# One program for slot preparation, layer norm, features and lookups of a graph attention and mixture-of-experts kernel, with inputs laid out in large pieces

## The chip, the cores and the metric

One core of one Trainium2 chip. The metric is the device time of one launch in microseconds (us), as the median of several runs. Input arrays are laid out on the host before the launch, and that is no part of the time.

## The reference, cut to what matters

3750 nodes with 256 values, 60000 edges sorted by target, 8 relations, 4 heads of 64 values.

```python
feat_all = jnp.einsum('ni,rhid->rnhd', layernorm(x), conv_weights)
el = sum(feat_all[edge_type, src] * attn_l[edge_type]); er = sum(feat_all[edge_type, dst] * attn_r[edge_type])
e = leaky_relu(el + er, 0.2)
alpha = softmax of e over the edges with one target
x = x + segment_sum(alpha * feat_src, dst) + h_bias
# then, for each node, two of eight experts, chosen by a router
x = x + tokens + sum over e: combine[:, e] * (gelu(tokens @ w1[e] + b1[e]) @ w2[e] + b2[e])   # tokens = layernorm(x)
```

## The kernel before, in words

The kernel consists of three programs (`nc.Block`), one after the other. At the end of each block the engines meet: none begins the next block before all have ended the last. Nodes are cut into 30 tiles of 128 (NW), edges into 528 slots of 128 edges (SLOTS), so that every slot lies within one tile of targets, its window. DVE is VectorE, ACT is ScalarE, PE is TensorE, POOL is GpSimd and SP is SyncE.

**First block.** SP loads targets and the whole of `x`, ACT stores the edges as an edge table in HBM and loads the weights `wsb` in 16 transfers of 256-byte pieces. DVE counts how many targets lie below each tile (L406, 29 times), takes the moments of `x` (L415, L418), works out the tile and the window of each slot (L425 to L455), folds the attention vectors into the weights (L465, L467) and, from the gathered edges, makes the indices, break tables, row summaries and flags of the slots (L511 to L560). ACT normalizes tiles (L311) and copies them turned into `xnT` (L317), and PE turns them and multiplies them by the folded vectors, which gives the logits `lts` of the nodes (L369). POOL adds the bias to `x` in one instruction (L279). Last, DVE splits the target logits into three bf16 parts `er3` (L563 to L568).

**Second block.** For each node tile PE forms the features: 128 nodes by 8 x 256 values, in four groups `c` of 512 columns, each with two fp32 matmuls (L603). ACT copies each group out of one of four PSUM banks (L660) and stores the tile into `node_rows` in HBM (L664). Between tiles PE looks up the target logits of 16 slots with matmuls of a bf16 selector `sel` and `er3` of the window (L621). `sel` is made by DVE (L694) from targets that SP spreads over the partitions (L673). DVE then masks the three parts by relation (L710, L717) and adds them up (L725), eight slots at a time. The 16 slots have a place of their own in `pse` (four banks), so that PE fills one half while DVE empties the other. There are 33 groups of 16 slots for 30 tiles. In the listing a register holds the window; PE computes it before each pair of lookups. When all features are in HBM, POOL gathers the rows of the first 24 slots into `G_first` (L644).

**Third block.** 22 chunks of 24 slots: softmax over segments, weighted sums, and windows with the experts. The diff doesn't touch it.

Of the kernel before, what the change touches and what calls it, by code (L numbers as in the profile page):

```python
# [24 lines left out]
ALU = mybir.AluOpType  # L25
# [3 lines left out]
P = 128  # L29
# [22 lines left out]
def gnn_moe(nc, x, src, dst, etype, conv_w, attn_l, attn_r, h_bias, router_w, w1, b1, w2, b2, out):  # L52
    N, D = x.shape
    E = src.shape[0]
    R, H, _, HD = conv_w.shape
# [8 lines left out]
    TF = E // P  # L64
    TREST = E - TF * P
# [19 lines left out]
    NCONST = 11 + CP2  # L85

    edges = nc.dram_tensor("edge_tiles", [T + 1, 3 * P], I32, kind="Internal").ap()
# [6 lines left out]
    col = lambda a: a.rearrange("(a d) -> a d", a=1)  # L94

    with ExitStack() as ctx:
# [13 lines left out]
        etyp = sb("etyp", [P, SB * P], F32)  # L110
# [24 lines left out]
        st1 = ExitStack()  # L135
        with st1:
            xn = sb("xn", [P, 6, D], F32, st1)
            xnT = sb("xnT", [P, KD, NP + P], F32, st1)
            wsb = sb("wsb", [P, KD, R, D], F32, st1)
            wa = sb("wa", [P, KD, 2, RH], F32, st1)  # L140
            lts = sb("lts", [P, NW, 2, RH], F32, st1)
            er3 = sb("er3", [P, NW, 3, RH], BF16, st1)
            with ExitStack() as c1:
                xt = sb("xt", [P, NW, D], F32, c1)
                keys = sb("keys", [P, SB, P], F32, c1)
                brk = sb("brk", [P, SB, P + 1], F32, c1)
                summ = sb("summ", [P, SB, 4], F32, c1)
                rows = sb("rows", [1, 4, SB * P], F32, c1)
                dlb16 = sb("dlb16", [P, SB, P], BF16, c1)
                crow = sb("crow", [1, 4, NC], F32, c1)  # L150
                winrow = sb("winrow", [1, SB * P], F32, c1)
                newp = sb("newp", [1, PAIRS], F32, c1)
                nprod = sb("nprod", [1, PAIRS], F32, c1)
                pow2 = sb("pow2", [1, CP2], F32, c1)
                dst_i = sb("dst_i", [CP, E // CP], I32, c1)
                dst_w = sb("dst_w", [CP, E // CP], BF16, c1)
                cmp = sb("cmp", [CP, 4, E // CP], BF16, c1)
                cnt = sb("cnt", [CP, NW - 1], F32, c1)
                ones = sb("ones", [P, P], F32, c1)
                sti = sb("sti", [P, 4, NW + 1], I32, c1)  # L160
                stf = sb("stf", [P, 6, NW + 1], F32, c1)
                slot_id = sb("slot_id", [P, SB, 1], F32, c1)
                ge = sb("ge", [P, SB, NW - 1], F32, c1)
                ged = sb("ged", [P, SB, NW - 1], F32, c1)
                win = sb("win", [P, SB], F32, c1)
                tile_f = sb("tile_f", [P, SB], F32, c1)
                tile_i = sb("tile_i", [P, SB], I32, c1)
                wtmp = er_all[:, :, :].rearrange("p s h -> p (s h)")[:, 0:R * D]

                space = G_first[:, :, :].rearrange("p s x -> p (s x)")  # L170
                att = space[:, 0:R * D]
                padr = sb("padr", [2, 3 * P], I32, c1)
                eg = sb("eg", [P, SB, 3 * P], I32, c1)
                ert = eg[:, :, :].rearrange("p k e -> p (k e)").bitcast(F32)\
                    .rearrange("p (n t c) -> p n t c", n=2, t=NW)
                ef, ix = [space[:, R * D + n * SB * 3 * P:R * D + (n + 1) * SB * 3 * P]
                          .rearrange("p (k n e) -> p k n e", k=SB, n=3) for n in range(2)]
                stat = sb("stat", [P, NW, 6], F32, c1)
                mv = sb("mv", [P, NW, 2], F32, c1)
                rstd = sb("rstd", [P, NW], F32, c1)  # L180
                std = sb("std", [P, NW], F32, c1)
                shift = sb("shift", [P, NW], F32, c1)
                hb = sb("hb", [P, D], F32, c1)
                psc = pb("psc", c1)
                pst = [pb(f"pst{i}", c1) for i in range(4)]
                psl = [pb(f"psl{i}", c1) for i in range(2)]
                psx = pb("psx", c1)

                s_const = sem("constants_ready")
                s_ident = sem("identity_ready")  # L190
                s_dst = sem("dst_loaded")
                s_x = sem("x_loaded")
                s_w = sem("weights_loaded")
                s_att = sem("attention_loaded")
                s_pad = sem("pad_rows_ready")
                s_et = sem("edge_tiles_stored")
                s_dv = sem("vector_steps_1")
                s_cnt = sem("counts_ready")
                s_cntp = sem("counts_summed")
                s_tile = sem("slot_tiles_ready")  # L200
                s_eg = sem("slot_edges_gathered")
                s_ix = sem("slot_indices_ready")
                s_tp = sem("transposes_done_1")
                s_te = sem("transposes_copied_1")
                s_var = sem("variance_ready")
                s_std = sem("std_ready")
                s_xn = sem("xn_ready")
                s_wa = sem("attention_folded")
                s_lt = sem("logits_done")
                s_le = sem("logits_copied")  # L210
                s_ls = sem("logit_tables_stored")
                s_rstd = sem("inverse_std_ready")
                s_wl = sem("source_vectors_folded")
                s_hb = sem("bias_loaded")
                s_wr = sem("slot_windows_turned")
                s_br = sem("segment_breaks_ready")
                s_sm = sem("row_summaries_ready")
                s_cr = sem("crossing_rows_ready")

                with nc.Block() as block:  # L220
                    @block.sync
                    def _(eng):
                        eng.dma_start(dst_i[:, :], dst.rearrange("(p f) -> p f", p=CP)).then_inc(s_dst, 16)
                        eng.wait_ge(s_const, 1)
                        eng.dma_start(xt[:, 0:FULL, :],
                                      x[0:FULL * P, :].rearrange("(t p) f -> p t f", p=P)).then_inc(s_x, 16)
                        eng.dma_start(xt[0:REST, FULL, :], x[FULL * P:N, :]).then_inc(s_x, 16)
                        eng.dma_start(hb[:, :], h_bias.partition_broadcast(P)).then_inc(s_hb, 16)
                        for n, a in enumerate((attn_l, attn_r)):
                            if n:  # L230
                                eng.wait_ge(s_wl, 1)
                            eng.dma_start(att, a.rearrange("r h d -> (r h d)").partition_broadcast(P))\
                               .then_inc(s_att, 16)

                        eng.wait_ge(s_br, 1)
                        eng.dma_start(dloc_rows.rearrange("(k s) e -> s k e", s=P), dlb16[:, :, :]).then_inc(s_ls, 16)
                        eng.dma_start(brk_rows.rearrange("(k s) e -> s k e", s=P), brk[:, :, :]).then_inc(s_ls, 16)
                        eng.wait_ge(s_ls, 32)
                        for h in range(H):
                            eng.dma_start(brkt[h * C:(h + 1) * C, :, :],  # L240
                                          brk_rows[0:SLOTS, :].rearrange("(c s) e -> s c e", s=C)).then_inc(s_ls, 16)
                        eng.wait_ge(s_xn, NW + 1)
                        eng.dma_start(xh.rearrange("(t p) f -> p t f", p=P), xt[:, :, :]).then_inc(s_ls, 16)
                        eng.wait_ge(s_ls, 16 * (3 + H))

                    @block.gpsimd
                    def _(eng):
                        eng.memset(xt[:, FULL, :], 0.0).then_inc(s_const, 1)
                        eng.memset(ident[:, :], 0.0).then_inc(s_const, 1)
                        eng.memset(zero16[:, :], 0.0).then_inc(s_const, 1)  # L250
                        eng.memset(zero_i[:, :], 0).then_inc(s_const, 1)
                        eng.memset(zrow[:, :], 0.0).then_inc(s_const, 1)
# [9 lines left out]
                        for n in range(CP2):  # L262
                            eng.memset(pow2[:, n:n + 1], float(2 ** n)).then_inc(s_const, 1)
# [1194 lines left out]
```

## Time and profile before

| | us |
|---|---|
| median of 3 runs | 1338.31 (1333.67 to 1341.77) |
| profiled execution, its own time | 1333.11 |
| its span, first to last instruction | 1331.3 |
| PE busy / DVE busy / ACT busy / POOL busy | 1116.9 / 953.5 / 607.8 / 594.9 |

Busy time counts an instruction from its start to its end. Matmuls overlap, so a busy PE need not be at its peak. The idle time of an engine is put down to what it waited for last.

### The profile page before, as it was taken

The numbers are of one execution on the slowest core, as the hardware profiler recorded it, in microseconds if no ns is written. First come the engines' busy times: TensorE is split into PE (matmuls) and PEld (weight loads), VectorE is DVE, ScalarE is ACT, GpSimd is POOL, SyncE is SP. The second block draws the span as 40 slices with busy tenths as digits, with TensorE's granted clock in tenths as the row PEclk, the third lists the DMA queues.
The fourth block names the chain that finished last, engine by engine and source line by source line (L and its number), as shares of the span: only waits on it lengthen the run. The fifth ranks groups of instructions, "written<-read, shape, count | busy, mean of one in ns | idle before, by whom it ended". The sixth has DMA issues, their size and how long they took to land.

```text
span 1331.3 us, 26785 instructions
## 1 busy us (share of the span) xinstructions
PE 1116.9 (84%) x5811; PEld 812.6 (61%) x5812; DVE 953.5 (72%) x2713; ACT 607.8 (46%) x1867; POOL 594.9 (45%) x613
## 2 busy tenths in 40 slices
PE   0676999999605588899888999999889899999998
PEld 0263444444203366777677777777777777888887
DVE  8984887888844477677677677777777777566664
ACT  0732333333103355554554555555555555655554
POOL 0240000000367777777777777777777730000000
PEclk9997999999756799899999999999999999999999
DMA  7127545555455334334333343333334460000000
GB/s 243 62 43 239 226 201 203 224 194 215 160 155 168 98 102 108 102 105 109 104 105 105 104 108 105 101 107 104 107 102 109 101 57 9 14 16 16 16 16 6
DMA packets 73488, 148.62 MB, mean 112 GB/s; under 512 B 24121, under 2 KB 47810, under 8 KB 69298
## 3 DMA queue, kind: packets, MB, share of 16 engines
q0 software_dynamic: 25664, 71.30, 20.9%
q1 hardware_dynamic: 33415, 41.65, 9.8%
q10 hardware_dynamic: 14315, 34.77, 6.6%
q14 instruction: 79, 0.65, 0.2%
q8 instruction: 15, 0.25, 0.1%
HBM read 107.46 MB, written 40.94 MB: 111 GB/s over the span
## 4 chain that ended last, share of the span: by engine, by line
PE 32%; DVE 17%; issue 13%; POOL 4%; ACT 2%; DVEq 2%; ACTq 0%; DMA 0%; POOLq 0%
PE psh L1050 14%; PE py L999 8%; PE ph L986 6%; POOL G_second L870 2%; POOL G_third L870 2%; DVE rq L1337 1%; DVE xo L1295 1%; DVE rs L1339 1%; DVE rq L1338 1%; DVE xn L1341 1%; PE psW L1020 1%; ACT G_first L1150 1%; DVE xo L1303 1%; DVE xr L1322 1%; DVE xr L1318 1%
## 5 line engine op out<-in xcount | busy, mean ns | idle before, releaser
L999 PE MATMUL py<-w2s,hT 128*128 128x256 f32 x992 | 261.2, 386 | 14.2 <-ACT hT L1118 14.1
L986 PE MATMUL ph<-hacc,w1s 128*128 (+1 forms) x1984 | 262.0, 278 | 0.0
L986 PEld LDWEIGHTS ph<-hacc,w1s 128*128 128x128 f32 x1984 | 246.6, 191 | 20.9 <-issue 10.3
L1118 ACT ACTIVATE hT<-ph,b1s 128x128 f32<-128x128 f32 x496 | 150.4, 359 | 197.8 <-PE ph L986 197.8
L603 PE MATMUL psf<-wsb,stg 128*128 128x512 f32 x480 | 215.7, 603 | 10.7 <-ACT stg L650 10.7
L1295 DVE SCALAR_TENSOR_TENSOR xo<-py,comb,xo 128x256 f32 (+1 forms) x248 | 119.8, 483 | 121.6 <-PE py L999 79.5
L870 POOL DMA_INDIRECT G_first<-node_rows,ir x168 | 178.1, 1060 | 49.1 <-issue 46.0
L870 POOL DMA_INDIRECT G_second<-node_rows,ir x168 | 176.9, 1053 | 49.3 <-issue 46.3
L870 POOL DMA_INDIRECT G_third<-node_rows,ir x168 | 176.3, 1049 | 49.1 <-issue 47.1
L999 PEld LDWEIGHTS py<-w2s,hT 128*128 128x128 f32 x992 | 169.3, 191 | 33.8 <-ACT hT L1118 19.4
L603 PEld LDWEIGHTS psf<-wsb,stg 128*128 128x128 f32 x480 | 89.9, 192 | 112.9 <-issue 101.6
L644 POOL DMA_INDIRECT G_first<-node_rows,ir x24 | 23.6, 984 | 244.1 <-DMA node_rows<-fsb 237.1
L1050 PE MATMUL psh<-G_first,OH 128*128 128x260 f32 x384 | 108.4, 433 | 8.0 <-issue 6.1
L725 DVE TENSOR_REDUCE er_all<-tprod 128x768 f32 x66 | 101.4, 1536 | 8.9
L660 ACT COPY fsb<-psf 128x512 f32<-128x512 f32 x120 | 66.1, 589 | 65.6 <-PE psf L603 65.6
L1050 PEld LDWEIGHTS psh<-G_first,OH 128*128 128x128 f32 x384 | 77.9, 213 | 29.1 <-issue 15.6
L1050 PE MATMUL psh<-G_third,OH 128*128 128x260 f32 x336 | 87.9, 406 | 6.2 <-issue 5.6
L1050 PE MATMUL psh<-G_second,OH 128*128 128x260 f32 x336 | 87.6, 406 | 6.6 <-issue 4.5
L717 DVE TENSOR_TENSOR tprod<-pse,tmask 128x768 f32<-128x768 f32 x66 | 63.2, 957 | 37.8 <-PE pse L621 33.4
L1268 DVE TENSOR_TENSOR OH<-iota_f,dloc 128x512 f32<-128x512 f32 x132 | 86.4, 681 | 0.1
L1050 PEld LDWEIGHTS psh<-G_second,OH 128*128 128x128 f32 x336 | 62.2, 197 | 23.0 <-issue 13.3
L1050 PEld LDWEIGHTS psh<-G_third,OH 128*128 128x128 f32 x336 | 62.1, 196 | 22.4 <-issue 12.2
(264 smaller groups left out, 1457.7 us busy)
## 6 DMA issues: line engine op xcount, KB each, us to landing
node_rows<-fsb ACTq DMA_DIRECT2D x30, 1040.0 KB, 4.6
dlb<-slot_targets SPq DMA_DIRECT2D x34, 512.0 KB, 3.8
residual_rows<-xt SPq DMA_DIRECT2D x1, 3840.0 KB
xin<-residual_rows SPq DMA_DIRECT2D x30, 128.0 KB, 3.1
xt<-in_x_dram SPq DMA_DIRECT2D x1, 3712.0 KB
out_dram<-xo SPq DMA_DIRECT2D x29, 128.0 KB
G_first<-node_rows,ir POOLq DMA_INDIRECT x192
G_second<-node_rows,ir POOLq DMA_INDIRECT x168
```

The costliest lines, as they stand in the source:

```text
L603: mm = eng.matmul(psf[c][:, :], stg[:, b, k, :], wsb[:, k, 2 * c:2 * c + 2, :].rearrange("p r d -> p (r d)"), start=(k == 0), stop=(k == K ...
L644: eng.indirect_dma_start(G_first[:, j, :], None, feat_rows, bass.IndirectOffsetOnAxis(ap=ir2[:, j // HALF, j % HALF:j % HALF + 1], axis=0) ...
L660: eng.copy(fsb[:, b, 2 * c:2 * c + 2, 0:D], psf[c][:, :].rearrange("p (r d) -> p r d", r=2)).then_inc(s_fa, 1)
L717: eng.tensor_tensor(tprod[:, :, :, :], pse[:, half * EH * P:(half + 1) * EH * P] .rearrange("p (s x) -> p s x", s=EH)[:, :, 0:3 * RH] .rea ...
L725: eng.tensor_reduce(er_all[:, bass.ds(g * EH, EH), :], tprod[:, :, :, :].rearrange("p s m h -> p s h m"), AX, ALU.add).then_inc(s_ev, 1)
L870: eng.indirect_dma_start(G[q // 2][:, q % 2 * HALF + j, :], None, feat_rows, bass.IndirectOffsetOnAxis(ap=ir2[:, q, j:j + 1], axis=0))\
L986: mm = eng.matmul(ph[e % 2][:, hh * P:(hh + 1) * P], w1s[:, k, e, hh * P:(hh + 1) * P], hacc[:, bass.ds(r, 1), k * P:(k + 1) * P] .rearran ...
L999: mm = eng.matmul(py[e % 2][:, 0:D], hT[:, e % 2, hh, :], w2s[:, hh, e, :], start=(hh == 0), stop=(hh == KD - 1))
L1050: eng.matmul(bank_of(at), OH[:, j, :], G[b][:, j, :], start=False, stop=False)\
L1118: eng.activation(hT[:, e % 2, hh, :], ph[e % 2][:, hh * P:(hh + 1) * P], ACT.Gelu, bias=b1s[:, e, hh:hh + 1]).then_inc(s_ge, 1)
L1268: eng.tensor_tensor(OH[:, 4 * q:4 * q + 4, :], iota_f[:, :].unsqueeze(1).to_broadcast([P, 4, P]), dloc[:, bass.ds(c * C + 4 * q, 4)].unsqu ...
L1295: eng.scalar_tensor_tensor(acc, py[e % 2][:, 0:D], comb[:, bass.ds(r, 1), e], acc, ALU.mult, ALU.add).then_inc(s_ya, 1)
```

## The change

The first two blocks become one, without loops, and with another order of work. The host lays out `x` with 3840 rows, the edge table, and the weights as partition x row x 2048, so that one transfer of the weights has pieces of 2 KB.

- `x` is loaded, normalized and stored in five groups of six tiles, through a buffer `xt` of 12 tiles. A group is loaded when the group two before it has been given the bias by POOL and stored.
- Feature tile t = 0 begins when the first tiles are turned. Turning of later tiles, their logits and their normalization stand between the groups `c` of earlier tiles. Features have three PSUM banks in place of four, turning has two of four, and logits share one.
- DVE does the preparation of the slots beside the features of tiles 0 to 13. PE turns the slot tables at tile 12 and the row summaries at tile 13.
- Lookups stand behind the groups of tiles 14 to 29, some eight slots behind each. `pse` has two banks, so it holds eight slots. The layout of `er3` is window, column, part, and DVE first adds up the three parts (from PSUM), then masks and adds over relations for 16 slots together.

```diff
+        XR = 12
+        XG = 6
+        TR = 20
+        GROUPS = NW // XG
+        NQ = SLOTS // 8
+        first_turn, later = 12, 14
...
+            er3 = sb("er3", [P, NW, RH, 3], BF16, c1)
+            psf = [pb(f"psf{i}", c2) for i in range(3)]
+            pse = pb("pse", c2, (P, 1024))
...
+            def lookups_at(t, c):
+                if t < later:
+                    return range(0)
+                k, n = (t - later) * 4 + c, (NW - later) * 4
+                return range(NQ * k // n, NQ * (k + 1) // n)
...
+                    for g in range(GROUPS):
+                        eng.wait_ge(s_xh, g + 1)
+                        eng.dma_start(xh[g * XG * P:(g + 1) * XG * P, :].rearrange("(t p) f -> p t f", p=P),
+                                      xt[:, g % 2 * XG:(g % 2 + 1) * XG, :]).then_inc(s_xs, 16)
+                        if g + 2 < GROUPS:
+                            eng.wait_ge(s_xs, 16 * (g + 1))
+                            load_x(g + 2)
...
+                    def lookups(g):
+                        n = g // 2
+                        if g % 2 == 0:
+                            fresh[0] = eng.value_load(new_in_group[0:1, n:n + 1], min_val=0, max_val=255)
+                            eng.wait_ge(s_st, n + 1)
+                        if g == 0:
+                            eng.wait_ge(s_tv, 2 * SB)
+                        else:
+                            eng.wait_ge(s_ev, g)
+                        for q in range(4):
+                            eng.reg_add(wreg, wreg, (fresh[0] >> (g % 2 * 4 + q)) & 1)
+                            w = eng.snap(wreg, min_val=0, max_val=NW - 1)
+                            for s in range(2 * q, 2 * q + 2):
+                                mm = eng.matmul(pse[:, s * P:s * P + 3 * RH],
+                                                sel[:, n % 2, (g % 2 * 8 + s) * P:(g % 2 * 8 + s + 1) * P],
+                                                er3[:, bass.ds(w, 1), :, :].rearrange("p a c m -> p (a c m)"),
+                                                start=True, stop=True)
+                        mm.then_inc(s_eu, 1)
...
+                        for c in range(4):
+                            for u in nth(turned_at(t), c):
+                                turn(u)
+                            for u in nth(logits_at(t), c):
+                                logits(u)
+                            features(t, c)
+                            for g in lookups_at(t, c):
+                                lookups(g)
...
+                    eng.wait_ge(s_le, NW)
...
+                    for n in range(NEG):
+                        if n + 1 < NEG:
+                            selectors(n + 1)
+                        do.put(eng.tensor_tensor(tmask[:, :, :],
+                                                 iota_f[:, 0:R].unsqueeze(1).to_broadcast([P, EG, R]),
+                                                 etyp[:, n * EG:(n + 1) * EG].unsqueeze(2).to_broadcast([P, EG, R]),
+                                                 ALU.is_equal))
+                        for half in range(2):
+                            g = 2 * n + half
+                            eng.wait_ge(s_eu, g + 1)
+                            eng.tensor_reduce(found[:, half * 8:half * 8 + 8, :],
+                                              pse[:, :].rearrange("p (s x) -> p s x", s=8)[:, :, 0:3 * RH]
+                                              .rearrange("p s (c m) -> p s c m", m=3), AX, ALU.add).then_inc(s_ev, 1)
+                        eng.wait_ge(s_ev, 2 * n + 2)
                         do.sync()
+                        do(eng.tensor_tensor(found[:, :, :].rearrange("p s (h r) -> p s h r", h=H),
+                                             found[:, :, :].rearrange("p s (h r) -> p s h r", h=H),
+                                             tmask[:, :, :].unsqueeze(2).to_broadcast([P, EG, H, R]), ALU.mult))
+                        do(eng.tensor_reduce(er_all[:, n * EG:(n + 1) * EG, :],
+                                             found[:, :, :].rearrange("p s (h r) -> p s h r", h=H), AX, ALU.add))
```

## Rows read from the trace of the kernel before

**Rows 1.** Busy time by stretch: us, then PE, PEld, DVE, ACT, POOL; PEclk, DMA share, GB/s.
```profile
0.00:110.00 110.00, 51.16 (x224) 36.03 (x225) 96.01 (x215) 36.90 (x113) 26.32 (x36) 0.99 0.46 136
110.00:120.40 10.40, 5.47 (x7) 2.38 (x8) 0.75 (x1) 1.42 (x4) 0.45 (x3) 0.50 0.66 214
120.40:346.40 226.00, 225.90 (x955) 109.64 (x953) 180.78 (x206) 79.30 (x177) 0.00 (x0) 1.00 0.53 207
346.40:385.70 39.30, 7.95 (x48) 3.13 (x48) 23.18 (x26) 0.00 (x0) 23.63 (x25) 0.53 0.39 118
385.70:1331.30 945.60, 826.39 (x4579) 661.42 (x4579) 652.76 (x2266) 490.15 (x1573) 544.48 (x550) 0.96 0.33 84
```

**Rows 2.** Timeline where the second block begins: start, duration, engine, line, operation.
```profile
108.56 1.16 DVE L568 TENSOR_TENSOR er<-eg 128x960 bf16<-128x960 f32 x1
...
114.92 9.41 PE L603 MATMUL psf<-wsb,stg 128*128 128x512 f32 x15 [10.72 <-ACT stg L650]
...
121.37 0.59 ACT L660 COPY fsb<-psf 128x512 f32<-128x512 f32 x1 [2.04 <-PE psf L603]
123.08 0.59 ACT L660 COPY fsb<-psf 128x512 f32<-128x512 f32 x1 [1.13 <-PE psf L603]
```

**Rows 3.** Timeline from the last store of features to the third block.
```profile
346.41 0.34 ACTq L664 DMA_DIRECT2D node_rows<-fsb  x1
...
351.94 1.17 POOL L644 DMA_INDIRECT G_first<-node_rows,ir  x1 [237.10 <-DMA node_rows<-fsb]
...
385.69 0.11 POOL L853 MEMSET comb<- 128x8 f32 x1 [3.13 <-POOLq L591]
```

**Rows 4.** Groups by line, 120 to 345 us: busy us, mean ns, idle before.
```profile
L725 DVE TENSOR_REDUCE er_all<-tprod 128x768 f32 x58 | 89.3, 1540 | 7.8
...
L717 DVE TENSOR_TENSOR tprod<-pse,tmask 128x768 f32<-128x768 f32 x58 | 55.5, 957 | 36.0 <-PE pse L621 32.4
...
L694 DVE TENSOR_SCALAR sel<-dlb,iota_p 128x2048 bf16<-128x2048 bf16 x30 | 22.3, 743 | 1.8 <-DMA dlb<-slot_targets 1.8
```

**Rows 5.** Timeline: lookups without a wait, then after a wait for DVE.
```profile
345.46 0.84 PE L621 MATMUL pse<-er,sel 128*128 x16
...
347.10 1.51 DVE L725 TENSOR_REDUCE er_all<-tprod 128x768 f32 x1
...
348.96 1.34 PE L621 MATMUL pse<-er,sel 128*128 x8 [2.66 <-DVE er_all L725]
```

**Rows 6.** Groups of DVE by line and shape.
```profile
L1268 DVE TENSOR_TENSOR OH<-iota_f,dloc 128x512 f32<-128x512 f32 x132 | 86.4, 681 | 0.1
...
L534 DVE TENSOR_REDUCE summ<-keys 128x5 f32<-128x640 f32 x1 | 0.8, 818 | 0.0
```

**Rows 7.** Stretch 4 to 8 us: busy by engine, PEclk, DMA share, GB/s.
```profile
4.00:8.00 4.00, 0.00 (x0) 0.00 (x0) 3.86 (x12) 0.00 (x0) 0.00 (x0) 1.00 1.07 365
```

**Rows 8.** Timeline of DVE: the moments of 30 tiles, first step.
```profile
23.32 9.89 DVE L415 BATCH_NORM_STATS2 stat<-xt 128x6 f32<-128x256 f32 x30
```

**Rows 9.** Timeline of ACT copying logits of node tiles, with one copy between the two.
```profile
97.77 0.21 ACT L321 COPY lts<-psl 128x64 f32<-128x64 f32 x1 [0.36 <-PE psl L369]
...
98.79 0.21 ACT L321 COPY lts<-psl 128x64 f32<-128x64 f32 x1 [0.36 <-PE psl L369]
```

**Rows 10.** Timeline of DVE: first and last step of the flags, first of `er3`.
```profile
96.68 0.06 DVE L544 MEMSET flag<- 1x4 f32 x1 [5.20 <-ACT rows L335]
...
101.53 1.24 DVE L558 TENSOR_SCALAR flag<-flag 1x2112 f32<-1x2112 f32 x1
...
104.59 0.66 DVE L563 CAST er<-lts 128x960 bf16<-128x960 f32 x1
```

**Rows 11.** Timeline of POOL's bias addition and DVE's cast beside it.
```profile
63.86 16.45 POOL L279 TENSOR_TENSOR xt<-xt,hb 128x7680 f32<-128x7680 f32 x1 [14.36 <-ACT xn L311]
...
65.91 15.42 DVE L511 CAST G_first<-eg 128x1920 f32<-128x1920 int32 x1
```

**Rows 12.** PE busy time in 5 us of the third block; PEclk, DMA share, GB/s.
```profile
520.00:525.00 5.00, 3.07 (x14) 1.00 0.59 157
```

More of the change, by code:

```diff
@@ L49, in sync, with gnn_moe @@
         self.eng.wait_ge(self.sem, self.n)
[L52 to L55, printed above, removed]
+def gnn_moe(nc, x, edges, dst, conv_w, attn_l, attn_r, h_bias, router_w, w1, b1, w2, b2, out):
+    N, D = out.shape
+    E = dst.shape[0]
+    R, H, HD = attn_l.shape
     RH = R * H
@@ new lines, in _ @@
+                    moments(0)
+                    eng.wait_ge(s_dst, 16)
+                    do(eng.tensor_scalar(dst_i[:, :], dst_i[:, :], -1, N - 1, ALU.mult, ALU.add))
+                    do(eng.tensor_scalar(dst_i[:, :], dst_i[:, :], 7, None, ALU.arith_shift_right))
+                    do(eng.tensor_copy(dst_w[:, :], dst_i[:, :]))
+                    inverse(0)
+                    counts(1, 12)
+                    for c in range(4):
+                        eng.wait_ge(s_w[c], 16)
+                    fold(0, 0)
@@ new lines, in _ @@
+                    fold(0, 1)
+                    eng.engine_nop().then_inc(s_wa, 1)
+                    moments(1)
+                    fold(1, 0)
+                    inverse(1)
+                    fold(1, 1)
+                    eng.engine_nop().then_inc(s_wa, 1)
+                    counts(12, NW)
+                    eng.engine_nop().then_inc(s_cnt, 1)
+                    moments(2)
+                    inverse(2)
+                    moments(3)
+                    inverse(3)
+                    eng.wait_ge(s_cntp, 1)
@@ new lines, in _ @@
+                    moments(4)
+                    inverse(4)
+                    eng.wait_ge(s_wr, 1)
+                    do(eng.tensor_copy(winrow[:, :], pse[0:1, 0:SB * P]))
+                    do(eng.tensor_scalar(winrow[:, :], winrow[:, :], 1.0 / P, None, ALU.mult))
+                    do.put(eng.memset(newp[:, 0:1], 0.0))
+                    do(eng.tensor_tensor(newp[:, 1:PAIRS], winrow[:, 2:2 * PAIRS:2], winrow[:, 0:2 * PAIRS - 2:2],
+                                         ALU.subtract))
@@ L1429, in _, with _laid_out @@
                     eng.wait_ge(s_ya, (NW + 1) * (X + 1) + 2)
-_INS = ['x', 'src', 'dst', 'edge_type_8', 'L0_gnn_conv_weights', 'L0_gnn_attn_l', 'L0_gnn_attn_r', 'L0_gnn_h_bias',
+_INS = ['x', 'edge_tiles', 'dst', 'L0_gnn_conv_weights', 'L0_gnn_attn_l', 'L0_gnn_attn_r', 'L0_gnn_h_bias',
         'L0_ffn_router_w', 'L0_ffn_w1', 'L0_ffn_b1', 'L0_ffn_w2', 'L0_ffn_b2']
-_TURNED = ('x', 'src', 'dst', 'edge_type_8')
 _OUTS = [((3750, 256), 'float32')]
+def _laid_out(inputs, np):
+    a = {n: np.asarray(v) for n, v in inputs.items()}
+    x, dst = a['x'][::-1], a['dst'][::-1]
+    nodes, edges = x.shape[0], dst.shape[0]
+    tiles = -(-edges // P)
+    table = np.zeros((tiles + 1, 3, P), np.int32)
+    for n, (row, pad) in enumerate(((a['src'][::-1], 0), (a['edge_type_8'][::-1], 0), (dst, nodes))):
+        flat = np.full((tiles + 1) * P, pad, np.int32)
+        flat[:edges] = row
+        table[:, n, :] = flat.reshape(tiles + 1, P)
+    rows = np.zeros((-(-nodes // P) * P, x.shape[1]), np.float32)
+    rows[:nodes] = x
+    r, h, d, hd = a['L0_gnn_conv_weights'].shape
+    a['x'] = rows
+    a['dst'] = dst
+    a['edge_tiles'] = table.reshape(tiles + 1, 3 * P)
+    a['L0_gnn_conv_weights'] = a['L0_gnn_conv_weights'].reshape(r, h, d // P, P, hd).transpose(3, 2, 0, 1, 4)\
+        .reshape(P, d // P, r, h * hd)
+    return {n: np.ascontiguousarray(a[n]) for n in _INS}
 def kernel(**inputs):
@@ L1445 @@
     arrays, args = {}, []
[L1446 to L1448 removed]
+    for name, a in _laid_out(inputs, _np).items():
         arrays[f"in_{name}_dram"] = a
```

1019 lines of the change are left out of this document (483 added, 536 removed).

## The prediction

> **What bounds the kernel now.** I read first the busy time by stretch, cut where the blocks meet [rows 1]. The first block (to 110 us) has DVE busy for 96 of 110 us and PE for 51: preparation is a chain on DVE. In the second block PE is busy for 225.9 of 226 us: features set the pace. From 346 to 386 us PE is all but idle, since POOL gathers. The third block, 945.6 us, isn't touched. So all that can change is when POOL's first gather begins, 351.94 us now [rows 3]. After it come 24 gathers, and the third block begins at 385.69: 33.75 us that stay, because each gather waits for all features.
>
> Then the timelines at the joints. The first feature matmul starts at 114.92, 5 us after DVE's last step of the first block ended [rows 2]. One group `c` is two matmuls, and ACT's copies follow each other by 123.08 - 121.37 = 1.71 us; a tile is 6.84 us. [...] Of the last store, 5.53 us pass until POOL gathers [rows 3].
>
> **The sum, up to tile 14.** Features no longer wait for the first block. `x` comes in a first transfer of 0.79 MB: 2.2 us at 365 GB/s [rows 7], plus the latency, say it is there at 5 us. Moments of six tiles are 6 x 0.33 us [rows 8] and as much again for aggregation, root, DVE's target steps in between and the inverse; then normalize, turn, copy. I take 12 us for the first feature matmul (9 to 16). The weights of all groups (2.1 MB, after 1 MB of `x` and targets) are there at some 11 us by the same rate.
>
> Tiles 0 to 13 are 14 x 6.84 = 95.8 us, plus 2.7 for the clock. Between them lie 28 turned tiles: two transposes each; at the rate of a feature matmul (1.71 us for 2 x 512 columns) 128 columns take 0.21, and I take 0.24 a tile, 6.7 us. 30 logits: two of them took 1.02 us [rows 9]; part of it was waiting, and I take 0.45 each, 13.5 us (to 25 if they don't fit so well). Counts, windows, slot tables and summaries are 40 small transposes with ACT's copies in turn, 8 us. PE reaches tile 14 at 12 + 95.8 + 2.7 + 6.7 + 13.5 + 8 = 139 us (133 to 155).
>
> What hides the rest of the first block: DVE's 96 us of work [rows 1] lie beside PE's 127, most of it in time. `x` of the last group waits for store, load and bias of an earlier one on SP, but its tiles are wanted only at tile 9. One behaviour helps: DVE's cast took 15.42 us beside POOL's bias addition of 16.45 us, and ended 1 us after it [rows 11]; now POOL's piece is a fifth, 3.3 us. A collision costs DVE at most that, PE's queued work covers it, and I count nothing; without the cover it would be up to 16 us. [...]
>
> **The joint at tile 14.** The last logits are copied 3 us before tile 14 (two groups stand behind them). DVE then makes `er3`: 5.1 us before (104.59 to 109.72 by [rows 10] and [rows 2]); its strided halves may lose the fast casts (0.66 us), so 7 us. The first selector 0.74 us [rows 4], the flags 6.1 us [rows 10]. Only then comes the second selector and the first sum over parts. PE waits meanwhile: the first eight lookups end 6.5 us after tile 14 begins, the second eight, which wait for DVE's sum, 14.3 us after it. PE is idle for some 8 us, and its clock falls again, 2.5 us: 139 + 14.3 + 2.5 = 156 us.
>
> **The lookups, the term that decides.** `pse` now holds eight slots, not sixteen. PE can't look up the next eight before DVE has read the last eight. DVE's round for 16 slots, from rows: sum over parts, 768 elements from PSUM: a contiguous reduce of 640 took 0.82 [rows 6], so 0.95; then mask 512 elements, 0.68 [rows 6], reduce 512, 0.68, selector 0.74, mask of 128 elements 0.29, sum of the next eight 0.95. With 0.04 between dependent steps and 0.1 of overlap between others it is 4.23 us from the start of one odd sum to the end of the next even one. Then PE: in the tail of the second block it began 0.35 us after DVE's reduce ended (347.10 + 1.51 to 348.96), and its eight lookups took 1.34 us, though sixteen that waited for nothing had taken 0.84 [rows 5]. My reading: the registers of each pair are worked out only behind the wait. A round is 4.23 + 0.34 + 1.3 = 5.87 us. In it PE needs two feature groups, 3.42, and the other eight lookups, which start early: 4.3 us. So DVE and the handover set the pace, and half a tile takes 5.87 us where it took 3.8.
>
> From the second lookup to the 64th, behind which the last group of features stands, there are 31 rounds: 182 us. 156 + 182 = 338; last group 1.7, ACT's copy 0.75, store until gather 5.53: POOL starts at 345.5 us, against 351.94: 6.4 us earlier. Everything later moves with it: 1333.11 - 6.4 = 1326.7 us for the profiled execution. The median of runs before is 5.2 us above its profiled one, so I forecast 1332 us as median. As a check by differences: features start 102.9 us earlier. A tile with its lookups took (346.4 - 114.9 - 2.7) / 30 = 7.63 us [rows 1, 2]. Tiles 0 to 13 lose 0.79 of it each, 11 us; 28 us of turns, logits and tables come in; tiles 14 to 29 take 14.3 + 2.5 + 182 + 1.7 = 200.5 us for 122, 78.5 us more. 102.9 + 11 - 28 - 78.5 = 7 us.
>
> **The rivals.**
> 1. The handover hides. If PE's sequencer works out the windows ahead, or DVE's steps are shorter, a round falls to PE's 4.3 us: 31 x 1.57 = 49 us less, 1283. For it: without a wait sixteen lookups took 0.84 us [rows 5]. Against: there the next half was free, here it isn't [rows 5]. Half of it gives 1308.
> 2. The sum over parts pays for its pattern, the case on the other side. L725, which reads with a stride of four floats, took 1.54 us for the same 768 elements [rows 4]. If a reduce of three neighbours in PSUM costs that, a round grows by 2 x 0.59 us, 31 rounds by 37 us: 1369. From 0.11 us more per reduce on the gain is gone. Against: L717 reads the same PSUM in 0.96 us [rows 4]. [...]
> 3. The front slips or the clock falls in the lookups: a late `x` group, ACT behind PE, or PE at the lower clock for part of the rounds. PE works 3.4 + 0.8 of 5.87 us there; 5 us of the third block with 3.07 us of work kept 1.00 [rows 12]. In the stretch after the features it was 0.53 [rows 1]. 10 to 30 us: 1342 to 1362.
> 4. The change moves nothing, as DVE, not PE, was first in line and stays so: that is my own case in large part.
>
> **How the numbers follow.** About 0.5% (6.7 us) is what a measurement of this kernel can tell from no change. My case has 0.58, with 14 us either way for the round (0.3 us each way is 9) and tile 14 (8): 1318 to 1346. Rival 1: 0.18. Rival 2: 0.08. Rival 3: 0.16. To leave out no more than 2 in 10 the range is 1300 to 1352. Faster: half of my case and rival 1, 0.47. Slower by over 0.5%, above 1345: rivals 2 and most of 3, and the edge of my case, 0.23. The same: 0.30.
>
> **What would show it.** In the profile after: first L603-like matmul at 12 us; tile 14 at 139; PE idle before lookups with DVE's reduce as the releaser, 8 us at tile 14 and some 1 us a round; copies of features 2.9 us apart in place of 1.71 from there on; the sum over parts at 0.95 us; first gather at 345, third block at 379. Wrong it would be by a round other than 5.9 us above all: each 0.1 us is 3 us of the end.

## The result

| | before | after |
|---|---|---|
| median of seven runs each | 1338.36 us (1333.67 to 1341.77) | 1346.70 us (1343.88 to 1354.50) |
| profiled execution | 1333.11 us, span 1331.3 | 1346.70 us, span 1344.9 |
| first gather of the second block | 351.94 us | 347.26 us |
| third block begins | 385.69 us | 380.25 us |
| third block lasts | 945.6 us | 964.65 us |

The changed kernel is slower by 0.78%: the ratio over all runs is 1.0078, its 95% interval 1.0052 to 1.0105 (the two medians alone differ by 8.3 us, 0.62%). I had forecast 1332 us and "faster" as the likeliest case. The table says where to look: the third block begins 5.44 us earlier, near the 6.4 forecast, and then takes 19 us more, though no line of it is in the diff.

### The profile page after: what moved, and what is told of

It reads as the page before. It is cut to its first block, busy times and chain, and to the rows that moved or that the text cites. A ratio compares the mean times of both kernels' runs of the same rounds, so it can differ in the third digit from the quotient of the medians.

```text
span 1344.9 us, 25735 instructions
## 1 busy us (share of the span) xinstructions
PE 1143.2 (85%) x5811; PEld 809.0 (60%) x5812; DVE 878.6 (65%) x2686; ACT 599.7 (45%) x1835; POOL 594.5 (44%) x613
## 3 DMA queue, kind: packets, MB, share of 16 engines
q8 instruction: 78, 1.28, 0.4%
## 4 chain that ended last, share of the span: by engine, by line
PE 34%; DVE 16%; issue 14%; POOL 4%; DVEq 2%; ACT 1%; DMA 0%; ACTq 0%; POOLq 0%
PE psh L1092 17%; PE py L1041 7%; PE ph L1028 6%; POOL G_second L912 2%; POOL G_third L912 2%; DVE xo L1337 1%; DVE rq L1379 1%; DVE rs L1381 1%; DVE rq L1380 1%; PE psW L1062 1%; DVE xn L1383 1%; DVE xr L1364 1%; DVE xr L1360 1%; DVE xo L1345 1%; PE psh L987 1%
## 5 line engine op out<-in xcount | busy, mean ns | idle before, releaser
L486 PE MATMUL psf<-wsb,xnT 128*128 128x512 f32 x480 | 234.5, 619 | 0.0
L912 POOL DMA_INDIRECT G_third<-node_rows,ir x168 | 182.2, 1085 | 49.7 <-issue 48.9
L436 ACT COPY fsb<-psf 128x512 f32<-128x512 f32 x120 | 70.3, 586 | 210.8 <-PE psf L486 209.4
L486 PEld LDWEIGHTS psf<-wsb,xnT 128*128 128x128 f32 x480 | 85.5, 195 | 69.4 <-issue 69.1
L1092 PE MATMUL psh<-G_first,OH 128*128 128x260 f32 x384 | 113.3, 447 | 8.3 <-issue 7.2
L1092 PE MATMUL psh<-G_second,OH 128*128 128x260 f32 x336 | 94.9, 431 | 7.6 <-issue 5.6
L760 DVE TENSOR_REDUCE found<-pse 128x256 f32<-128x768 f32 x66 | 63.0, 955 | 55.9 <-PE pse L504 55.8
L504 PEld LDWEIGHTS pse<-er,sel 128*128 128x128 bf16 x528 | 32.0, 97 | 97.2 <-issue 95.9
L504 PE MATMUL pse<-er,sel 128*128 x528 | 62.4, 210 | 27.7 <-issue 6.7
L1092 PEld LDWEIGHTS psh<-G_second,OH 128*128 128x128 f32 x336 | 66.5, 210 | 25.7 <-issue 14.6
```

What stands on the lines that cost most here:

```text
L436: eng.copy(fsb[:, b, 2 * c:2 * c + 2, 0:D], feature_bank(t, c)[:, :].rearrange("p (r d) -> p r d", r=2)).then_inc(s_fa, 1)
L486: mm = eng.matmul(feature_bank(t, c)[:, :], xnT[:, t % TR, k, :], wsb[:, k, 2 * c:2 * c + 2, :].rearrange("p r d -> p (r d)"), start=(k == ...
L504: mm = eng.matmul(pse[:, s * P:s * P + 3 * RH], sel[:, n % 2, (g % 2 * 8 + s) * P:(g % 2 * 8 + s + 1) * P], er3[:, bass.ds(w, 1), :, :].re ...
L760: eng.tensor_reduce(found[:, half * 8:half * 8 + 8, :], pse[:, :].rearrange("p (s x) -> p s x", s=8)[:, :, 0:3 * RH] .rearrange("p s (c m) ...
L912: eng.indirect_dma_start(G[q // 2][:, q % 2 * HALF + j, :], None, feat_rows, bass.IndirectOffsetOnAxis(ap=ir2[:, q, j:j + 1], axis=0))\
L1092: eng.matmul(bank_of(at), OH[:, j, :], G[b][:, j, :], start=False, stop=False)\
```

## The profile after

Busy time by stretch, cut where the first feature matmul starts, around tile 14, at the last store, and at the third block; the columns are those of [rows 1].

```profile
0.00:13.47 13.47, 1.55 (x7) 1.08 (x8) 7.13 (x26) 4.20 (x9) 2.02 (x26) 1.00 0.82 288
13.47:143.00 129.53, 126.04 (x445) 65.30 (x444) 75.02 (x185) 65.07 (x173) 22.86 (x13) 1.00 0.65 201
143.00:155.00 12.00, 5.59 (x22) 1.97 (x21) 9.98 (x16) 1.17 (x2) 0.00 (x0) 0.82 0.45 175
155.00:342.60 187.60, 167.96 (x756) 71.34 (x754) 131.68 (x191) 38.22 (x78) 0.00 (x0) 0.98 0.46 167
342.60:380.25 37.65, 1.03 (x9) 0.45 (x8) 3.35 (x5) 0.00 (x0) 22.74 (x25) 0.54 0.38 113
380.25:1344.90 964.65, 840.99 (x4579) 668.85 (x4579) 651.46 (x2266) 491.01 (x1573) 546.90 (x550) 0.94 0.32 84
```

PE is busy almost without a break (126 of 129.5 us) up to tile 14, stands half idle at tile 14, and is at 90% from there to the last store. The last row has the same instruction counts as its fellow of before [rows 1] on all five engines (x4579 on PE, x550 on POOL), and 19 us more.

The joint at tile 14, on PE (a row is start, duration, engine, line, operation, and the idle time before it):

```profile
13.47 3.62 PE L486 MATMUL psf<-wsb,xnT 128*128 128x512 f32 x4
...
137.84 5.37 PE L486 MATMUL psf<-wsb,xnT 128*128 128x512 f32 x12
145.81 0.59 PE L504 MATMUL pse<-er,sel 128*128 x4 [2.60 <-DVE sel L728]
146.64 0.59 PE L504 MATMUL pse<-er,sel 128*128 x4 [0.23 <-issue]
147.06 3.44 PE L486 MATMUL psf<-wsb,xnT 128*128 128x512 f32 x4
153.69 0.59 PE L504 MATMUL pse<-er,sel 128*128 x4 [3.18 <-DVE found L760]
154.44 0.67 PE L504 MATMUL pse<-er,sel 128*128 x4 [0.17 <-issue]
```

One round of 16 lookups, on PE and then on DVE:

```profile
205.64 1.95 PE L486 MATMUL psf<-wsb,xnT 128*128 128x512 f32 x4
207.82 1.28 PE L504 MATMUL pse<-er,sel 128*128 x8 [0.23 <-issue]
208.98 1.95 PE L486 MATMUL psf<-wsb,xnT 128*128 128x512 f32 x4
210.77 1.09 PE L504 MATMUL pse<-er,sel 128*128 x8
211.69 1.95 PE L486 MATMUL psf<-wsb,xnT 128*128 128x512 f32 x4
```

```profile
203.21 0.96 DVE L760 TENSOR_REDUCE found<-pse 128x256 f32<-128x768 f32 x1 [1.67 <-PE pse L504]
204.21 0.69 DVE L765 TENSOR_TENSOR found<-found,tmask 128x512 f32<-128x512 f32 x1
204.93 0.69 DVE L768 TENSOR_REDUCE er_all<-found 128x64 f32<-128x512 f32 x1
205.66 0.75 DVE L728 TENSOR_SCALAR sel<-dlb,iota_p 128x2048 bf16<-128x2048 bf16 x1
206.33 0.28 DVE L753 TENSOR_TENSOR tmask<-iota_f,etyp 128x128 f32<-128x128 f32 x1
206.53 0.95 DVE L760 TENSOR_REDUCE found<-pse 128x256 f32<-128x768 f32 x1
209.14 0.96 DVE L760 TENSOR_REDUCE found<-pse 128x256 f32<-128x768 f32 x1 [1.66 <-PE pse L504]
```

Read the two together. DVE goes from the start of an odd sum (203.21) to the end of the next even one (206.53 + 0.95 = 207.48) without a gap: 4.27 us. 0.34 us later, at 207.82, PE starts the next eight lookups; 1.32 us after that the next odd sum starts, at 209.14. The round is 5.93 us. PE's list of waits for the whole run has only this for lookups that wait for DVE's sum, most of it at tile 14:

```profile
PE pse L504 <- DVE found L760: 6.4, 4, 3.2
```

In a round PE's gap is the 0.23 us at 207.82, put down to "issue" (it waited for nothing that the profile shows).

Then the joint with the third block, and the waits of PE and POOL in it (for each line waited at: us in total, times, longest):

```profile
347.26 0.99 POOL L365 DMA_INDIRECT G_first<-node_rows,ir  x1 [224.70 <-DMA node_rows<-fsb]
...
380.25 0.11 POOL L895 MEMSET comb<- 128x8 f32 x1 [3.25 <-POOLq L271]
```

```profile
POOL ir L909 <- PE psh L1092: 8.0, 6, 3.0
POOL ir L909 <- issue: 3.4, 1, 3.4
...
PE psh L983 <- issue: 17.3, 6, 3.1
```

L983 is the matmul in `open_cell`, the helper that starts a window's sum in PSUM (`psh`). It opens each chunk, so it also opens each turn of PE's loop of three chunks. Six times PE sat idle ahead of it for about 3 us with nothing to wait for, first at 519.29 us:

```profile
519.29 0.30 PE L983 MATMUL psh<-zero 1*128 1x260 bf16 x1 [3.10 <-issue]
```

The six are 104 to 108 us apart, and seven turns have six jumps back. The trace of before has no such wait at its `open_cell` (L941). POOL's gathers, which come one behind the other and set the pace of that block, waited there for PE's matmuls into `psh` 3.6 us in all, never over 0.3 us at a time, and never at `ir` (L867); in the changed kernel it is 11.0 us, 8.0 of them at `ir`. What PE does in these idle stretches shows in the queues (packets, MB, share):

```profile
q8 instruction: 78, 1.28, 0.4%
q14 instruction: 81, 0.66, 0.2%
```

The same two queues of before:

```profile
q14 instruction: 79, 0.65, 0.2%
q8 instruction: 15, 0.25, 0.1%
```

q8 brings instructions, in packets of 16 KB (1.28 MB in 78). Between 400 and 1130 us it moved this, before and then after:

```profile
q8 instruction: 6, 0.10, 0.1%
q8 instruction: 60, 0.98, 0.6%
```

That is 54 packets more, nine for each of the six jumps back. The 6 of before had all come by 510 us, ahead of the first jump back (at 518.2 us): in the stretch with the six jumps, 510 to 1130 us, q8 moved nothing there, and 54 packets in the changed kernel. This gave me the theory to test.

**The theory.** The kernel before jumped back six times without an instruction packet, so it did not fetch the loop anew; the changed kernel did at each jump back, and idled 2.9 us for it (17.3 us in six). The text of the loop is the same in both. What the change moves is the loop's place: it writes out the loops ahead of it. So I suppose that place decides. I cut PE's program into pieces of one packet, and suppose that the loop of before starts near enough to the beginning of a piece to stay within as many as are kept, while the changed kernel's reaches into one more and is fetched anew in every turn. No row up to here shows this; the runs below test it.

My count of the built program takes four instructions for a float32 matmul and two for other matmuls, as the trace records them: in the changed kernel the 240 feature matmuls of L486 left 480 matmul and 480 weight load records, the 528 lookups of L504 528 and 528. It gives 4025 instructions on PE before and 6177 after. It is an estimate that can be off by some tens, and so can the places below that come from it. Divided by the packets of a program without refetch (15, and 78 - 54 = 24) this is 268 and 257 a packet; I take 256 as the estimate of a piece. The loop has about 1711 instructions. It starts 36 behind a multiple of 256 before, 140 behind one after: 36 + 1711 = 1747 lies within seven pieces, 140 + 1711 = 1851 needs eight. That seven are kept and eight are not is my assumption from these two.

**The rivals.** The unrolled program is slow by its length or kind, wherever the loop stands. Or the gathers are slower because of the way the tables lie and are written. Neither would care for 100 idle instructions.

## The experiments

Ten kernels; the median of before was 1337.77 us beside the first four, 1340.52 beside the next four and 1338.10 beside the last two. "Third block" is the span less the start of its first memset in the profiled execution, "idle" what PE waited ahead of `open_cell` with issue as the releaser (us, times; a wait of 0.2 us or less is none of the stretches).

| kernel | loop start, past a multiple of 256 | q8 packets | idle, times | third block | median | ratio to before, 95% |
|---|---|---|---|---|---|---|
| before | 36 | 15 | none | 945.6 | 1338.36 | |
| after | 140 | 78 | 17.3, 6 | 964.7 | 1346.70 | 1.0078 (1.0052 to 1.0105) |
| after, 156 more | 40 | 24 | 0.2, 1 | 956.2 | 1334.07 | 0.9969 (0.9947 to 0.9991) |
| after, 256 more | 140 | 79 | 17.6, 6 | 971.1 | 1347.21 | 1.0056 (1.0031 to 1.0081) |
| after, 190 more | 74 | 51 | 12.5, 4 | 964.0 | 1347.09, one run | |
| before, 104 more | 140 | 70 | 17.4, 7 | 967.3 | 1351.64 | 1.0092 (1.0059 to 1.0125) |
| before, 256 more | 36 | 16 | none | 953.4 | 1347.00 | 1.0067 (1.0039 to 1.0096) |
| before, 256 in two places | 36 | 16 | none | 951.8 | 1335.43 | 0.9974 (0.9955 to 0.9993) |
| after, loop written out | no loop | 63 | 0.3, 2 | 947.9 | 1332.24 | 0.9947 (0.9923 to 0.9972) |
| 156 more, other order on DVE | 40 | 24 | 0.2, 1 | 953.3 | 1318.17 | 0.9820 (0.9796 to 0.9844) |
| the same, flags earlier | 40 | 24 | 0.2, 1 | 948.8 | 1313.58 | 0.9803 (0.9779 to 0.9827) |
| the same, loop written out, no padding | no loop | 63 | 0.3, 2 | 948.5 | 1310.72 | 0.9805 (0.9771 to 0.9838) |

**Padding the changed kernel.** One pass of this loop, with its two waits that are met, is one instruction on PE: the page of the changed kernel counts 25,735 instructions on all engines, with 156 passes 25,892:

```diff
+                    for _ in range(156):
+                        for s in (s_tc, s_xn):
+                            eng.wait_ge(s, NW)
```

> The changed kernel with 156 more instructions on TensorE (waits that are already met) between the last lookup and the third block, where TensorE is idle. The program then holds the start of the third block's loop (1711 instructions, about) 40 instructions behind a multiple of 256, where the changed kernel has it 140 behind one and the kernel before 36. Theory (place of the loop): the six idle stretches of about 3 us ahead of a turn's first matmul are gone, the third block takes about 946 us again, the instruction packets on TensorE's queue fall from 78 to about 25, and the time is about 1328 us. Rival (the unrolled program is too long or too large in itself): six stretches of 3 us, 78 packets or more, about 1347 us. Rival (the gathers got slower by where the table lies or how it is written): about 1347 us.

> The changed kernel with 256 more instructions at the same place: the loop's start keeps its place against a multiple of 256 (140 behind). Theory (place of the loop): as the changed kernel, six stretches of about 3 us, about 54 packets more than a program with no refetch, 1347 us. A rival by which any padding there (its time, the longer program) helps expects it below 1340 us.

156 instructions take 12.6 us off the median, and 256 take nothing off. PE's line with 156:

```profile
PE psh L986 <- issue: 0.2, 1, 0.2
```

and its queue:

```profile
q8 instruction: 24, 0.39, 0.1%
```

The stretches are gone, the packets are down to one reading of the program, and q8 moved none between 510 and 1130 us. The kernel with 256 has them all. Both rivals fall: the layout is the same in the three kernels, and the longest program is as slow as the shortest. The time was 6 us over the 1328 expected, and the third block took 956 us where I had expected 946; more on this below.

> Padding of 190: the loop starts 74 behind a multiple of 256, and by the count of 1711 instructions it ends 1785 behind it, inside seven pieces of 256. Theory: seven pieces stay in TensorE's instruction memory, about 25 packets and no stretch of 3 us. If the limit lies lower, or the count is off by more than 7, 78 packets.

This missed:

```profile
518.61 0.39 PE L986 MATMUL psh<-zero 1*128 1x260 bf16 x1 [4.53 <-issue]
...
735.79 0.30 PE L986 MATMUL psh<-zero 1*128 1x260 bf16 x1 [4.63 <-issue]
838.55 0.39 PE L986 MATMUL psh<-zero 1*128 1x260 bf16 x1 [3.19 <-issue]
```

Three of the six jumps back stall (the fourth wait in the table is 0.17 us), and the packets, 51, are 27 above 24: three times nine, with all 27 between 510 and 1130 us. So the limit lies between 40 and 74 past a multiple of 256, lower than my count has it (81), and close to it only some of the turns fetch anew. Why some do and some don't I did not find out. The seven pieces thus account for the starts at 36 and 40 (no refetch) and at 140 (a refetch at every jump back), not for the start at 74.

**Padding the kernel before.** The same loop at the end of PE's second block (104 passes, or 256), on semaphores long met:

```diff
                         for n in range(NEG // 6 * 6, NEG):
                             lookups(n, n % 3)
+                        for _ in range(104):
+                            for s in (s_f, s_stg):
+                                eng.wait_ge(s, 1)
```

> The kernel before with 104 more instructions on TensorE at the end of its second block, where TensorE waits for the gathers: the third block's loop then starts 140 behind a multiple of 256, as in the changed kernel. Theory (place of the loop): six stretches of about 3 us ahead of the turn's first matmul, about 69 instruction packets instead of 15, and 1352 to 1357 us, 14 to 19 us over the kernel before. Rivals by which the unrolled first part or the layout of the inputs is to blame: no change, 1338 us.

It came as the theory has it: the kernel before, given the changed kernel's loop position, gets its stalls, six of 2.6 to 3.1 us (the seventh wait of the row is 0.17 us).

```profile
PE psh L944 <- issue: 17.4, 7, 3.1
```

```profile
q8 instruction: 70, 1.15, 0.3%
```

The time is 13.9 us over before, just short of the 14 to 19 expected, with none of the change's edits in it.

> The kernel before with 256 more instructions at the same place; the loop's start keeps its place (36 behind a multiple of 256). Theory: no change, 1338 us, 16 packets. If padding costs time by itself, it shows here.

A miss in the time, not in the fetches: 16 packets, no stretches, but 9.2 us slower. The waits have the cause: the padding outlasted PE's idle time. POOL's wait for the block to end is 12.1 us where it was 3.1, and the third block begins 7.4 us later (393.11 for 385.69):

```profile
POOL comb L856 <- POOLq L591: 12.1, 1, 12.1
```

So I placed the same 256 in two idle stretches, 120 there and 136 ahead of the window transposes of the first block:

```diff
                         eng.matmul(psc[:, 0:NW - 1], ones[0:CP, :], cnt[:, :], start=True, stop=True)\
                            .then_inc(s_cntp, 1)
+                        for _ in range(136):
+                            for s in (s_const, s_cnt):
+                                eng.wait_ge(s, 1)
```

> The kernel before with 256 more instructions on TensorE, 136 of them in its 17 us of idle time after the counts matmul of the first block and 120 at the end of the second block, so that neither stretch outlasts TensorE's idle time there (all 256 in one place took some 25 us and held the second block's end up by 7.4 us). The loop keeps its place, 36 behind a multiple of 256. Theory (place of the loop): no stretches of 3 us, 16 packets, the third block begins at 386 us and the time is 1338 us. If 256 instructions more, wherever they stand, slow the third block: over 1345 us.

1335.43 us, so 256 instructions in PE's idle time cost nothing; if anything the time is 0.3% lower, which I don't explain.

**The loop written out.**

```diff
-                    with eng.Fori(0, TURNS) as i:
+                    for i in range(TURNS):
```

> The changed kernel without padding, with TensorE's loop of the third block written out (7 turns of 3 chunks, some 10,300 instructions more). Theory (a turn back to code that no longer lies in TensorE's instruction memory costs 3 us): code in a straight row is fetched ahead, so the six stretches of 3 us are gone and the time is that of the padded kernel, 1334 us, with about 63 packets on the instruction queue. Rival (each fetch of an instruction packet costs, wherever it comes): as many packets as the changed kernel or more, so 1347 us or more, with the stall spread over the turn.

No jumps back, no stretches, and 39 packets more than one reading of the rolled program has, at no cost that shows: 1332.24 us. So it is the fetch behind a jump back that costs (54 packets, 17.3 us of stretches, 1346.70 us), not fetching as such.

**Who sets the round.** DVE's order in a round, changed on the kernel with 156 more:

```diff
-                        if n + 1 < NEG:
-                            selectors(n + 1)
-                        do.put(eng.tensor_tensor(tmask[:, :, :],
...
                         for half in range(2):
                             g = 2 * n + half
+                            if half == 1:
+                                if n + 1 < NEG:
+                                    selectors(n + 1)
+                                do.put(eng.tensor_tensor(tmask[:, :, :],
...
```

> The padded kernel of the first call (156 more instructions, loop 40 behind a multiple of 256) with VectorE's work of a round in another order: the selectors of the next group and the type mask stand between the two sums over parts instead of ahead of both, so that they lie beside the second eight lookups. My prediction's theory (a round is VectorE's 4.23 us, a handover of 0.34 and eight lookups of 1.3 us in a row): 1.03 us of it now lies beside the lookups, so a round is about 4.9 us, 31 rounds save about 30 us, the first gather comes at about 317 us and the time is about 1304 us. Rival (a round is TensorE's: two feature groups of 1.95 us and two times eight lookups of 1.0 us, which leaves VectorE's order slack; TensorE is busy 35.7 of each 40 us there): only the 6 us for which a lookup waits for a sum can go, the first gather comes at 341 to 347 us, and the time is 1328 to 1334 us.

The result, 1318.17 us, lies between the two. PE in this kernel:

```profile
203.38 1.96 PE L486 MATMUL psf<-wsb,xnT 128*128 128x512 f32 x4
205.17 1.08 PE L504 MATMUL pse<-er,sel 128*128 x8
206.09 1.95 PE L486 MATMUL psf<-wsb,xnT 128*128 128x512 f32 x4
207.88 1.11 PE L504 MATMUL pse<-er,sel 128*128 x8
208.83 1.95 PE L486 MATMUL psf<-wsb,xnT 128*128 128x512 f32 x4
```

From 203.38 to 208.83 a round is 5.45 us. PE has no gap left in the round: a feature group holds it for 1.79 us (203.38 to 205.17), eight lookups for 0.92 (205.17 to 206.09), twice each 5.4. The first gather came at 330.07, 17.5 us earlier than at 347.52 with padding alone: 0.5 us in each of 31 rounds, and some at tile 14. So DVE's chain did set the round, as I had predicted, and what stands behind it is PE at 5.4 us. My 4.9 us for the new round left that floor out.

Then the flags, on top of that:

```diff
+                    eng.wait_ge(s_tv, 2 * SB)
+                    S = SLOTS
+                    do.put(eng.memset(flag[:, :, 0:1], 0.0))
...
                     eng.wait_ge(s_le, NW)
                     do(eng.tensor_copy(er3[:, :, :, 0], lts[:, :, 1, :]))
...
                     selectors(0)
-                    eng.wait_ge(s_tv, 2 * SB)
-                    S = SLOTS
-                    do.put(eng.memset(flag[:, :, 0:1], 0.0))
...
```

> The same, with the crossing flags (6.0 us on VectorE) ahead of the target logits' three parts, where VectorE is idle for 23.7 us, and not between the first selectors and the first sum. Whichever engine sets the round, the first sum comes about 4.5 us earlier, as 1.5 us of the flags still stand ahead of the three parts; so 4 to 5 us under the kernel with the other order alone, 1324 to 1330 us by the theory that TensorE sets the round. If TensorE's feature groups fill the wait at tile 14 already, less than 3 us.

1313.58 us, 4.6 us less. That is the size expected, but the way there is not. DVE's first sum, with the flags in their old place and then ahead:

```profile
151.56 0.96 DVE L764 TENSOR_REDUCE found<-pse 128x256 f32<-128x768 f32 x1
...
149.52 0.96 DVE L764 TENSOR_REDUCE found<-pse 128x256 f32<-128x768 f32 x1 [1.81 <-PE pse L504]
```

It came 2.0 us earlier, not 4.5: the flags, now ahead, end at 140.50 (139.26 + 1.24) and hold up the three parts by 2.1 us (140.54 for 138.42), and the sum then waits for PE. The first gather came 2.6 us earlier (327.48), which fits the other case of my expectation, less than 3 us. The rest of the 4.6 lies within the scatter of the third block, so that the median met the forecast is luck. The intervals of the two ratios overlap, so the times alone don't settle this step.

Last, these two edits with the loop written out as above in place of the padding:

> The changed kernel with the three edits that helped, and no padding: selectors and mask between the two sums, the flags ahead of the three parts, and TensorE's loop of the third block written out. Theory: the gains are apart in place (first part, third block) and add up: 1312 to 1315 us, no stretch of 3 us, some 64 packets. If fetching the longer program gets in the way once the first part is tighter, over 1320 us.

1310.72 us, the fastest of all and a little under the 1312 expected: 2.0% under the kernel before (ratio 0.9805, 0.9771 to 0.9838), and 36 us under the change as it was made. It can't be told from the padded version, but needs no count of instructions.

## Why the prediction was wrong

**The step that failed** is in its first paragraph: "The third block, 945.6 us, isn't touched. So all that can change is when POOL's first gather begins", and then "Everything later moves with it". The block's text isn't touched, but its place in PE's program is. The change adds some 2150 instructions ahead of it on PE, and I had counted times only, never instructions. Of the block's 19 us more in the profiled pair, the experiments put 12 to 16 down to the refetch: 12.6 by the medians of the changed kernel with and without 156 more, 13.9 by before with and without 104 more. In the profiles the eight executions without the stall average 950.7 us for the block (945.6 to 956.2), the four with it 966.8 (964.0 to 971.1). The few us that remain are most likely scatter: the profiled execution of before had the shortest third block of them all, 5 us under the mean, as its time was 5.2 us under its median. Without the stall the change itself leaves the block as it was: its five profiles average 950.9 us, the three of the kernel before 950.3.

The loss reaches the end of the block by way of POOL's gathers. They waited for PE's matmuls into `psh` 3.6 to 7.2 us in the eight profiles without the stall and 11.0 to 14.0 in the four with it, and from the block's first memset to its last gather it was 691.5 to 697.0 us against 702.4 to 713.1. Why 17.3 us of stretches cost 12 to 16 and not their full length is argued, not shown: the gathers run ahead of PE and may cover part of each.

**Up to the third block** the total held within 2 us, but part of that is luck, as terms missed both ways:
- First feature matmul: forecast 12 us, measured 13.47.
- Start of tile 14: forecast 139, measured about 141.4, an estimate (137.84 and two of the three groups in that row).
- The clock: no run shows the sum's terms of 2.7 us at the start and 2.5 us at tile 14. In the changed kernel the first feature group took 3.62 us (from 13.47) and the one from 147.06 us 3.44, where a group in a round took 1.95 (from 205.64): 1.67 and 1.49 us more. The granted clock was 1.00 in the first of these stretches and 0.54 in the second.
- Second eight lookups' end at tile 14: forecast 156, measured 155.1 (154.44 + 0.67). So the joint took 13.7 us where 14.3 + 2.5 were forecast, which made up for the late start. The order of events was the one described; the clock in that stretch was 0.82, and PE's idle time before the two lookups 2.60 and 3.18 us by the rows, 5.8 for the 8 forecast.
- The round: forecast 4.23 + 0.34 + 1.3 = 5.87 us, measured 4.27 + 0.34 + 1.32 = 5.93. The sum over parts was forecast at 0.95, measured 0.955. The even lookups' slow start behind the wait (1.28 us against 0.92 of PE's time without one) is there, too. From the second lookup to the 64th it took 184.9 us (to 339.05 + 0.92) for the 182 forecast. The sign I had named, some 1 us of PE's idle time a round with DVE's reduce as the releaser, did not show; that DVE set the round was settled only by changing its order.
- Last store to first gather: forecast 5.53, measured 4.68 (342.58 to 347.26).
- First gather: forecast 345.5, measured 347.26. The forecast's own terms (338 + 1.7 + 0.75 + 5.53) add up to 346.0, so it had 0.5 us of gain too many. The gather comes 4.7 us earlier than before in place of 6.4. The third block then begins 5.4 us earlier.

With the stall taken away and nothing else, the changed kernel runs in 1334.07 us, 2 us from the 1332 forecast. In the changed kernel as it is, this gain of about 4 us is outweighed by the 12.6.

**The rivals.** 1, that the handover hides: it doesn't, and its floor of 4.3 us for a round was mis-sized. PE's own work is 5.4 us: I had put a feature group at 1.71 us (1.79), and counted one set of eight lookups where there are two. 2, that the sum over parts pays for its pattern, 1.54 us: measured 0.955, so no. The sum over three neighbours in PSUM took as long as L717 did for the same 768 elements (0.957 us [rows 4]). 3, that the front slips or the clock falls: the clock was 0.98 in the lookups, the front 1.5 us late, so no, though the time came out in its window by luck, as it did within my range of 1300 to 1352. 4, that the change moves nothing: the first two blocks moved, by 5 us. None of the four was the case that decided, and none of them had the third block change its own length.

## What to carry to other kernels

Before calling a block untouched, look at the loops in it. For the loop of some 1711 instructions on PE here, 104 idle instructions ahead of it added a refetch at every jump back (six, 13.9 us of the median), and 156 removed it (12.6 us). The refetch shows as idle time with issue as releaser ahead of the turn's first instruction, as often as there are jumps back (three times of six with the loop at 74), and as packets on the engine's instruction queue; compare that queue's count in every pair of profiles. Writing the loop out (1332.24 us), or moving it with idle instructions placed where the engine waits anyway (1334.07 us), gave the time back from 1346.70 us, and an edit should be judged only with its loops in the same position.

## What the runs showed of the hardware

- q8, the instruction queue that followed PE's program (24 packets with the loop rolled and no refetch, 63 with PE's loop written out, while q14 stayed at 81), moves packets of 16 KB (1.28 MB in 78), of 257 instructions each by the count of the changed kernel. 256 instructions more brought one packet more (78 to 79, 15 to 16).
- With the loop of some 1711 instructions at 36 or 40 past a multiple of 256, no stretch of idle time stood ahead of a turn (before, before with 256 more in one or two places, after with 156 more). At 140 all six jumps back had one (54, 53 and 53 packets between 510 and 1130 us in the three kernels, some nine a jump), at 74 three of the six (27 packets). The positions come from a count that is an estimate.
- A jump back with its refetch idled PE for 2.6 to 3.1 us with the loop at 140 (after, after with 256 more, before with 104 more), and 3.2 to 4.6 us with the loop at 74.
- Fetching in straight order kept up with the loop written out: 63 packets for a program of some 16,400 instructions by the count, and the waits with issue as releaser ahead of `open_cell` came to 0.3 us in all.
- Waits that were already met took time: with 256 instructions of them behind the last lookups, which ended at 365.05 us (363.72 + 1.33), the third block began at 393.1. Less the 3.1 us that the close of the block takes otherwise this is 25 us, an estimate of 0.1 us an instruction.
